# Second feed-forward of a two-layer kernel: dense experts on three batches, sorted tiles on five

**Profiler page.** The page is one execution under the profiler, slowest core; times in us unless marked ns, Lnnn a source line. Parts: engine busy times, 40 slices in busy tenths (PEclk is TensorE's granted clock), DMA queues, the critical chain, the costliest instruction groups (busy, mean ns, idle before and its releaser), DMA issues.

```text
span 297.5 us, 6260 instructions
## 1 busy us (share of the span) xinstructions
PE 277.2 (93%) x2157; PEld 238.8 (80%) x2157; DVE 190.9 (64%) x607; ACT 166.4 (56%) x354; POOL 96.2 (32%) x144
## 2 busy tenths in 40 slices
PE   1999998899999999999999999997899999999996
PEld 0477876688877887898988897787679889999986
DVE  2797969488899998347757587636857722432106
ACT  2494349878867668323543643869326632566470
POOL 1167005558856433010651131100101710155520
PEclk9999999999999999999999999999999999999999
DMA  7693100089900000270000000000000157911132
GB/s 183 220 307 21 3 0 2 1 235 227 181 9 2 1 2 0 48 275 2 0 2 0 0 3 0 3 0 0 2 1 2 54 178 207 295 41 40 35 99 71
DMA packets 20431, 20.49 MB, mean 69 GB/s; under 512 B 2002, under 2 KB 14954, under 8 KB 20401
## 3 DMA queue, kind: packets, MB, share of 16 engines
q1 hardware_dynamic: 18992, 18.09, 21.7%
q0 software_dynamic: 1120, 1.88, 3.1%
q10 hardware_dynamic: 288, 0.13, 0.2%
HBM read 15.86 MB, written 4.24 MB: 68 GB/s over the span
## 4 chain that ended last, share of the span: by engine, by line
PE 69%; DVE 17%; issue 5%; POOL 4%; DMA 2%; ACT 2%; SPq 0%; DVEq 0%; POOLq 0%
PE bank L1258 12%; PE bank L1437 10%; PE bank L1231 7%; PE bank L1232 7%; PE bank L1233 7%; PE bank L1425 5%; PE bank L1418 5%; DVE xhat_sb L914 3%; PE bank L1216 3%; DVE sum_sb L851 3%; PE bank L1176 3%; POOL p_sb L649 2%; PE bank L1187 2%; DMA ctx_tok_sb<-in_ctx 2%; DVE negmax_sb L840 2%
## 5 line engine op out<-in xcount | busy, mean ns | idle before, releaser
L792 ACT ACTIVATE hT_sb<-bank,cols_sb 128x512 f32<-128x512 f32 x72 | 48.6, 688 | 53.1 <-PE bank L1233 52.6
L649 POOL TENSOR_TENSOR p_sb<-p_sb,recip_sb 128x480 f32<-128x480 f32 x32 | 31.6, 987 | 45.5 <-DVE recip_sb L854 45.5
L1153 DVE SCALAR_TENSOR_TENSOR x_sb<-bank,wts_sb,x_sb 128x128 f32<-128x128 f32 x96 | 27.1, 343 | 26.6 <-PE bank L1437 17.0
L1258 PEld LDWEIGHTS bank<-we_sb,hT_sb 128*128 128x128 f32 x320 | 37.1, 192 | 1.2 <-issue 0.5
L1258 PE MATMUL bank<-we_sb,hT_sb 128*128 128x128 f32 x320 | 37.9, 276 | 0.0
L701 POOL TENSOR_TENSOR rstd_sb<-veps_sb,minus_half_sb 128x4 f32<-128x4 f32 (+1 forms) x11 | 11.0, 998 | 66.1 <-DVE veps_sb L906 65.8
L1437 PE MATMUL bank<-w_sb,hT_sb 128*128 128x128 f32 x256 | 31.5, 276 | 0.0
L1437 PEld LDWEIGHTS bank<-w_sb,hT_sb 128*128 128x128 f32 x256 | 30.4, 192 | 1.2 <-issue 0.4
L802 ACT ACTIVATE p_sb<-bank,bias_t_sb 128x128 f32<-128x128 f32 x60 | 17.0, 370 | 16.3 <-PE bank L1418 16.3
L692 POOL DMA_INDIRECT ys_hbm<-w_kv_sb,targets_sb x15 | 14.4, 957 | 30.8 <-DVE w_kv_sb L823 30.5
L1187 PE MATMUL bank<-ident_sb,p_sb 128*120 128x128 f32 x128 | 19.7, 280 | 2.7 <-POOL p_sb L649 2.4
(11 more groups left out here) (217 smaller groups left out, 608.3 us busy)
## 6 DMA issues: line engine op xcount, KB each, us to landing
xs_hbm<-col_rows_sb SPq DMA_DIRECT2D x1, 2145.0 KB, 17.8
we_sb<-in_L_ffn_We SPq DMA_DIRECT2D x1, 2048.0 KB, 8.8
w_sb<-in_L_ffn_We SPq DMA_DIRECT2D x8, 256.0 KB, 3.6
w_after_sb<-in_L_ffn_We SPq DMA_DIRECT2D x7, 256.0 KB, 4.2
w_kv_sb<-in_L_xattn_w_kv SPq DMA_DIRECT2D x2, 512.0 KB, 6.7
w_sb<-in_L_ffn_w SPq DMA_DIRECT2D x1, 1024.0 KB, 9.9
w_kv_sb<-xs_hbm SPq DMA_DIRECT2D x15, 65.0 KB, 3.4
x_sb<-in_x SPq DMA_DIRECT2D x1, 512.0 KB, 7.1
```

The lines of the kernel that those rows point to most:

```text
L649: nc.gpsimd.tensor_tensor(p0[j % 4], p0[j % 4], recip0[:, j % 2, :].unsqueeze(2) .broadcast_to([128, HG, SK]), ALU.mult).then_inc(probs_re ...
L792: nc.scalar.activation(hT[:, u % 2, c, :], ps(item)[:, :], ACT.Relu if n == 1 else ACT.Silu, bias=cols[:, col:col + 1]).then_inc(read(item ...
L1153: last = nc.vector.scalar_tensor_tensor(out=x[:, b, :], in0=ps(key)[:, C * i:C * (i + 1)], scalar=w, in1=x[:, b, :], op0=ALU.mult, op1=ALU ...
L1258: last = nc.tensor.matmul(ps(key)[:, C * i:C * (i + 1)], hT[:, unit_at[(n, p, e)] % 2, c, 128 * i:128 * (i + 1)], we2[:, e, c, :], start=( ...
```

**Timings so far.**

| what | value |
|---|---|
| median of three runs (298.64, 299.18, 299.67) | 299.18 us |
| span of the profiled execution, first to last instruction | 297.5 us |
| TensorE (PE) busy | 277.2 us, 93% |
| VectorE (DVE), ScalarE (ACT), GpSimd (POOL) busy | 64%, 56%, 32% |
| one `up` matmul of 512 columns (chain of waits) | 0.23 us |
| one `gT` transposition of a group of four tiles (chain of waits) | 0.44 us |
| one page of 128 rows, from issue to landing | 3.4 us |
| last tile's `dnt` ends (chain of waits) | 281.99 us |
| output product of half 1's attention (`o1`) starts on PE | 207.93 us |
| VectorE copies the transposed probabilities (`pT1`) for it | 207.13 to 207.82 us |
| wait of PE ahead of half 0's bias product (`b2`), for VectorE's copy of the weights | 1.40 us, until 213.70 us |

**Reference program.**

```python
logits = relu(xf @ Wr1 + br1) @ Wr2 + br2
gates = softmax(logits)
tg, ti = top_k(gates, 2)
tg = softmax(tg / 2)
out = silu(xf @ Ws1 + bs1) @ Ws2 + bs2            # shared expert, every token
for e in range(8):                                # 128 -> 512 -> 128
    h = silu(xf @ We1[e] + be1[e]) @ We2[e] + be2[e]
    out = out + sum(tg * (ti == e))[:, None] * h
x = x + tanh(g_ffn[1]) * out
```

**Modification.** Batch 3 goes from the dense experts to the sorted tiles. The shared expert still takes it with half 0. A dense unit of half 0 has `up` matmuls of 384 columns and three `part` items. The sorted part has 5 batches and 17 tiles (`2 * 5 + 7`) where it had 4 and 15. Batch 3's rows are ranked alone in `("rank", 0)` and sent by `("scatter", 0)` while half 1 is still in its attention; `("rank", 1)` and four scatter items of two indirect transfers each follow where the one ranking and its four scatter items stood. The tiles' first-layer weights have 16 places, and tile 16 takes that of tile 0. `comb` adds ten products where it added eight.

```diff
-    TILES = 2 * HALF // 128 + E - 1
+    DENSE = 3
+    SB = B - DENSE
+    SROWS = SB * TOK
+    TILES = 2 * SROWS // 128 + E - 1
...
+    W1_SLOTS = 16
...
+    def batches_of(n, p, e):
+
+        if n == 3 and e < E:
+            return range(DENSE)
+        return range(HB * p, HB * (p + 1))
+
     def parts_of(unit):
-        return [("part", *unit, i) for i in range(HB)]
+        return [("part", *unit, i) for i in range(len(batches_of(*unit)))]
...
-    scatters = [("scatter", i) for i in range(HB)]
+    scatters = [("scatter", i) for i in range(1, SB)]
     rest = [[("stats", 2, 1)], sum(rest, []), [("xhat", 2, 1)], [("xT", 2, 1)], [("q1", 1)],
-            [("s1", 1), ("s1exp", 1)], [("top", 3, 0), ("tau", 0)], [("hot", 3, 0), ("weights", 3, 0)], [("pT1", 1)],
+            [("s1", 1), ("s1exp", 1)], [("top", 3, 0), ("tau", 0)], [("hot", 3, 0), ("weights", 3, 0)],
+            [("rank", 0), ("pT1", 1), ("scatter", 0)],
             [("o1", 1), ("stats", 3, 1)],
...
-            [("rank",), *scatters],
+            [("rank", 1), *scatters],
...
             for k in range(2):
-                sp.wait_ge(scattered[k], 16 * (HB - 1))
+                sp.wait_ge(scattered[k], 16 * (SB - 1))
             load_w1(range(0, TG))
             for k in range(2):
-                sp.wait_ge(scattered[k], 16 * HB)
+                sp.wait_ge(scattered[k], 16 * SB)
...
-                    for i in range(HB):
-                        b = HB + i
+                    for i in range(SB):
+                        b = DENSE + i
                         for k in range(2):
                             last = nc.vector.scalar_tensor_tensor(out=x[:, b, :], in0=y_of[:, k, i, :],
...
-                    last = product(dst[:, :], parts["w1" if n == 1 else "we1"][1:], xn_parts, slice(at, at + 128),
-                                   slice(HALF * p, HALF * (p + 1)))
+                    width = TOK * len(batches_of(n, p, e))
+                    last = product(dst[:, 0:width], parts["w1" if n == 1 else "we1"][1:], xn_parts,
+                                   slice(at, at + 128), slice(HALF * p, HALF * p + width))
                 elif kind == "rank":
...
+                    early = HB - DENSE
+                    first_b, end_b = (0, early) if item[1] == 0 else (early, SB + 1)
```

More of the change, by code:

```diff
@@ L43, in flamingo_kernel @@
     SLOTS = TILES * 128
-    PAGES = HALF // 128
+    PAGES = SROWS // 128
     RING = 3
     CW = C + 2
-    FREE = 1 + 2 * HALF
+    FREE = 1 + 2 * SROWS
+    W1_SLOTS = 16
     def group_tiles(g):
@@ L307, in flamingo_kernel @@
         xnT = sb("xnT", [C, N])
-        w_q = sb("w_q", [C, INNER])
-        w_kv = sb("w_kv", [C, 2 * INNER])
-        w_out = sb("w_out", [128, CH, C])
+        w_wide = sb("w_wide", [128, 3 * INNER + CH * C])
+        w_q = w_wide[:, 0:INNER]
+        w_kv = w_wide[:, INNER:3 * INNER]
+        w_out = w_wide[:, 3 * INNER:].rearrange("p (k c) -> p k c", c=C)
         w1 = sb("w1", [C, E, HID0])
@@ L394, in flamingo_kernel @@
         filled = sb("filled", [128, PAGES])
-        sel = sb("sel", [128, HB + 1, E], BF16)
+        sel = sb("sel", [128, SB + 1, E], BF16)
         more = sb("more", [128, E, PAGES])
@@ L399, in flamingo_kernel @@
         start_of = sb("start_of", [128, E])
[L400 to L403, removed]
+        slot_of = sb("slot_of", [128, SB, E])
+        slot_k = sb("slot_k", [128, 2, SB, E])
+        slot_f = sb("slot_f", [128, 2, SB])
+        slots = sb("slots", [128, 2, SB], I32)
         targets = sb("targets", [128, TILES], I32)
@@ L416, in flamingo_kernel @@
         bias_t = sb("bias_t", [128, HC1, TILES])
-        comb_w = sb("comb_w", [128, HB, 2])
+        comb_w = sb("comb_w", [128, SB, 2])
         hT = sb("hT", [128, 2, HC1, HALF])
@@ L430, in w1_tile @@
             per = E * HID0 // HID1
+            j = j % W1_SLOTS
             if j < per:
@@ L435, in w1_tile @@
             return w1_after[:, HID1 * (j - 2 * per):HID1 * (j - 2 * per + 1)]
-        x_rows_wide = w_kv[:, 0:TILES * CW].rearrange("p (j c) -> p j c", c=CW)
+        x_rows_wide = w_wide[:, INNER:INNER + TILES * CW].rearrange("p (j c) -> p j c", c=CW)
         x_rows = x_rows_wide[:, :, 0:C]
-        y_of = w_q[:, :].rearrange("p (k b c) -> p k b c", k=2, c=C)
+        y_of = w_wide[:, 0:2 * SB * C].rearrange("p (k b c) -> p k b c", k=2, c=C)
         xsT = pT0_all[:].rearrange("p r h q -> p r (h q)")
@@ L442, in flamingo_kernel @@
             .rearrange("p (r c q) -> p r c q", r=RING, q=128)
-        xs_hbm = nc.dram_tensor("xs_hbm", (E * HALF + 128, CW), F32).ap()
+        xs_hbm = nc.dram_tensor("xs_hbm", (E * SROWS + 128, CW), F32).ap()
         ys_hbm = nc.dram_tensor("ys_hbm", (FREE + SLOTS, C), F32).ap()
@@ L508, in half_of @@
             return slice(HB * p, HB * (p + 1))
+        final_of = {b: n + 1 for n, b in enumerate([*range(DENSE, B), *range(DENSE)])}
         def bcast_rows(src, rows):
@@ L554, in _ @@
             load(xs_hbm.rearrange("(j s) c -> s j c", s=64),
-                 zero_rows.unsqueeze(1).broadcast_to([64, E * HALF // 64 + 2, CW]), "xs_clear")
+                 zero_rows.unsqueeze(1).broadcast_to([64, E * SROWS // 64 + 2, CW]), "xs_clear")
             wait_full(sp, ("s0", STEPS - 1))
@@ L572, in load_w1 @@
                 for j in js:
+                    if j >= W1_SLOTS:
+                        wait_full(sp, ("upt", j - W1_SLOTS))
                     e = sp.snap(e_regs[j], min_val=0, max_val=E - 1)
@@ L591, in _ @@
             for k in range(2):
-                at = HALF * k + 1
-                sp.dma_start(y_of[:, k], ys_hbm[at:at + HALF, :].rearrange("(i p) c -> p i c", p=128)) \
+                at = SROWS * k + 1
+                sp.dma_start(y_of[:, k], ys_hbm[at:at + SROWS, :].rearrange("(i p) c -> p i c", p=128)) \
                     .then_inc(gathered, 16)
-            for i, b in enumerate([*range(HB, B), *range(0, HB, 2)]):
-                sp.wait_ge(x_ready, i + 1 if b >= HB else HB + b + 1)
+            for b in [*range(DENSE, B), *range(0, DENSE, 2)]:
+                sp.wait_ge(x_ready, final_of[b])
                 sp.dma_start(out[b], x[:, b, :]).then_inc(stored, 16)
@@ L668, in _ @@
                         nc.gpsimd.memset(filled[:, m:m + 1], 128.0 * m).then_inc(tables_ready, 1)
-                    nc.gpsimd.memset(sel[:, HB, :], 0.0).then_inc(tables_ready, 1)
-                    for b in range(HB):
-                        nc.gpsimd.iota(xhat_wide[:, HB + b, C:C + 1], [[0, 1]], base=1 + 128 * b, channel_multiplier=1,
+                    nc.gpsimd.memset(sel[:, SB, :], 0.0).then_inc(tables_ready, 1)
+                    for b in range(SB):
+                        nc.gpsimd.iota(xhat_wide[:, DENSE + b, C:C + 1], [[0, 1]], base=1 + 128 * b, channel_multiplier=1,
                                        allow_small_or_imprecise_dtypes=True).then_inc(tables_ready, 1)
@@ L676, in _ @@
                     i = item[1]
+                    pool.wait_ge(slots_ready, 1 if i < HB - DENSE else 2)
                     if i == 0:
-                        pool.wait_ge(slots_ready, 1)
                         pool.wait_ge(loaded["xs_clear"], 16)
@@ L685, in _ @@
                                 ap=slots[:, k, i:i + 1].bitcast(U32), axis=0),
-                            in_=xhat_wide[:, HB + i, :], in_offset=None).then_inc(scattered[k], 16)
+                            in_=xhat_wide[:, DENSE + i, :], in_offset=None).then_inc(scattered[k], 16)
                 elif item[0] == "dnt":
@@ L791, in _ @@
                         col = (ROW_BE1 + e * HC1 if e < E else ROW_BS1) + c
-                    nc.scalar.activation(hT[:, u % 2, c, :], ps(item)[:, :], ACT.Relu if n == 1 else ACT.Silu,
+                    width = TOK * len(batches_of(n, p, e))
+                    nc.scalar.activation(hT[:, u % 2, c, 0:width], ps(item)[:, 0:width], ACT.Relu if n == 1 else ACT.Silu,
                                          bias=cols[:, col:col + 1]).then_inc(read(item), 1)
@@ L804, in _ @@
                     last.then_inc(read(item), 1)
-            for b in range(1, HB, 2):
-                act.wait_ge(x_ready, HB + b + 1)
+            for b in range(1, DENSE, 2):
+                act.wait_ge(x_ready, final_of[b])
                 act.dma_start(out[b], x[:, b, :]).then_inc(stored, 16)
@@ L991, in _ @@
                     link(last)
-                    if n == 3 and p == 1:
-                        dve.wait_ge(tables_ready, 2 + TILES + PAGES + 1 + HB + 1)
+                    if n == 3:
+                        if p == 0:
+                            dve.wait_ge(tables_ready, 2 + TILES + PAGES + 1 + SB + 1)
+                        bs = slice(max(bs.start, DENSE), bs.stop)
                         link(nc.vector.tensor_scalar(xhat_wide[:, bs, C + 1], top_atf[:, bs, 1], 1.0, None, ALU.add))
-                        nc.vector.tensor_tensor(sel[:, 0:HB, :], hot[:, 0, bs], hot[:, 1, bs], ALU.add) \
-                            .then_inc(sel_ready, 1)
```

(52 more changed lines are left out.)

**Effect.** Slower: a run takes 0.82% more time than it did.

| | before | after |
|---|---|---|
| median | 299.19 us (12 runs, 298.64 to 301.46) | 303.32 us (12 runs, 299.85 to 307.67) |
| ratio, 95% interval | | 1.0082 [1.0053, 1.0111], slower |
| profiled execution, its span | 297.5 us | 300.2 us, 298.2 us |
| TensorE busy | 277.2 us | 270.5 us |

A ratio leaves out executions more than 1.5% above the shortest of the same kernel, here four of the twelve after (305.85 to 307.67 us, mean granted clock 0.968 to 0.971), so it says less than the two medians. The other eight lie between 299.85 and 303.61 us, and the profiled one is among the shortest: read its rows as a good case.

What follows compares the result with a forecast made beforehand. TensorE was taken as barely full, with the chain of routing, scatters and page loads taking back its gain. Terms: -4.0 (second transposition) + 3.8 (two more tiles) + 0.4 us (tail), called no change: 299.4 us, 8 in 10 between 297.0 and 301.6.

Steps and rivals of the forecast that it cites:

- Shorter units bring nothing: Dense units: by TensorE's work alone 8 us gained, but the chain of routing, scatters and page loads takes it back.
- Attention's output product 0.4 us later: Batch 3's slots stand on VectorE ahead of the copy this product waits for: about +0.4 us there.
- ranking 2 us sooner: After the bias product: the ranking, held before by VectorE's routing, starts 2 us sooner than at 227.75 us.
- second transposition at about 252 us: Sorted tiles: the second transposition, at 255.78 us before, waits for its pages at about 252 us, 4 us gained.
- from the ranking on, eight scatters and the pages take as long as before: Ranking to tiles: unchanged duration, last page of the first four landing at about 249 us, of the second at 254.
- The tail: At the end VectorE waits for returned rows: ten products for eight cost 0.7 us, three additions for four return 0.3.
- The way to slower: The ranking starts no sooner, VectorE and exposed waits eating the 2 us: 301.2 us; chance of slower 0.35.

**Why the prediction was wrong.**

The main cause of the slowdown, 1.0082 [1.0053, 1.0111], is that the tiles' pages, which had landed about 2 us ahead of TensorE, now land when it wants them or later, so every late page goes into the time. With the tiles reading zeros, neither these pages nor the weights waiting for a scatter, and all other work as it was, the ratio is 1.0015 [0.9998, 1.0031]: 0.0067 x 299.2 = 2.0 of the 2.5 us. With throwaway matmuls in TensorE's waits, each later group's pages issued ahead of its weights and the first weights ahead of the last scatters, everything computed, the kernel took 298.49 us against 299.20 us before, ratio 0.9980 [0.9963, 0.9997]; with the throwaway matmuls alone it was 1.0055 [1.0021, 1.0088]. The profiled execution of the changed kernel, one of its shortest at 300.2 us, shows no wait for a page; two other traces do (2.5 us in all in an execution of 304.78 us with the throwaway matmuls, 0.6 us in one of 303.94 us with the up products put back to 512 columns).

- **Shorter units bring nothing: right.** The forecast put about 8 us of TensorE work against a chain that takes it back. TensorE's waits in that part grew from 3.2 to 6.9 us, and 27 throwaway matmuls (6.2 us) put into them cost no time: 300.95 us.
- **Attention's output product 0.4 us later, ranking 2 us sooner, second transposition at about 252 us: near in time** in the profiled execution, with 0.23 us (208.16 for 207.93), 1.99 us (225.76 for 227.75) and 251.31 us. For the last of these luck has a part: the forecast had TensorE wait for its pages there, and it did not wait, having come about 1.8 us later by a fallen clock. The 4.5 us gained there went into two tiles more: the last tile's copy started at 281.84 us, where it was 282.03, and VectorE's last addition ended at 295.40 us, where it was 295.39.
- **The step that failed: "from the ranking on, eight scatters and the pages take as long as before".** They took longer, and not always alike. In the profiled execution itself the starts of the eight scatters spread over 10.51 us where it was 9.45, so that from the ranking to the first page's issue it was 16.1 us for 15.2; in the other traces with the pages tied to the scatters they spread over 10.5 to 11.7 us. And a landing time read from one trace is not fixed: with the throwaway matmuls in the waits, one execution's last scatter took 6.15 us to land, its pages followed, TensorE waited 1.61 and 0.60 us, and the execution took 304.78 us. Before the change about 2 us of slack left room for such delays; the forecast spent the slack and priced its loss at nothing, where the runs show about 2.0 us. Of the Trainium skill, "DMA: Bandwidth & Descriptors", section "Issuing engines are not separate DMA queues", says that transfers started by different engines run on the same 16 DMA engines and interleave. The trace agrees: the scatter of 6.15 us, issued by GpSimd, went out amid 1 MB of weights that SyncE issued from 238.07 us on. But with the up products put back to 512 columns the last scatter also went out amid 1 MB of weights and landed in 3.89 us, so the weights alone don't explain the 6.15 us.
- **The clock was left out.** The forecast took TensorE at full speed. In the profiled execution the clock fell to a mean of 0.64 of full speed in 236 to 240 us behind new waits, and 24 matmuls took 4.50 us for 2.68. Most of it probably went into time in which TensorE would else have waited: by their issue plus 3.4 us the last pages of the first two groups landed at 246.9 and 252.1 us, no sooner than it would have come. That is argued, not shown. For the ratio it is the smaller part: throwaway matmuls in the waits alone gave 1.0055 [1.0021, 1.0088], which overlaps the interval of the change, and on top of the pages of zeros 0.9982 [0.9960, 1.0005] for 1.0015 [0.9998, 1.0031]. Its share, about 1 us by the last two medians (300.13 and 299.09 us), is not shown beyond the intervals.
- **The tail: about the right size, by luck.** Forecast was 0.4 us on VectorE. That came to nothing: the returned rows came 0.3 us later and two products more cost 0.65 us, but one addition fewer and a wait of 0.61 us for TensorE that was gone gave it back. But seven stores on SyncE for six made the span 0.7 us longer; with five of the eight on SyncE's queue and three on ScalarE's, one trace had the end 2.0 us after the last addition, where it was 2.8 us.
- The forecast of no change, 299.4 us, is about what the kernel takes when waits are filled and pages are zeros or come ahead of the weights (299.09 and 298.49 us), which is not the kernel that was forecast. The way to slower that it named, the ranking no sooner, was not the one that came.

What stays open: how the 2 us of late pages divide between slow scatters and pages that stand behind weights, since one run changed both orders; why the eight scatters take 1 us longer even where each lands as fast (a median of 2.3 us from issue to landing, 2.4 us before; on GpSimd the changed kernel waits for the slots ahead of every batch's scatters, where it waited once, and no run took that out); and what makes the clock fall where TensorE hadn't waited.

**What to carry to other kernels.**

Work taken from the engine that hides a chain is worth only the slack that the chain had, and once that is gone the chain's own spread from run to run is added to the time: read slack from the trace as a reserve, not as a gain to be taken. Before shortening such work, shorten the chain: put small transfers that something waits for ahead of large ones that nothing waits for yet. When the median of a change is off by more than its profiled execution shows, look at the spread and the clock of all executions before explaining the one trace.

**What the hardware showed that was not expected.**

- Behind the same wait the clock fell in some executions and not in others: in 208 to 216 us, behind the wait for the attention's output product, it was 1.00 in the profiled execution of the changed kernel, 0.56 and 0.59 with the up products at 512 columns, 0.74 and 0.83 with the tiles reading zeros. The wait was 2.8, 3.1 and 2.8 us. Of 26 executions of kernels whose trace has this wait at 2.8 us (the changed kernel, its tiles reading zeros, its stores moved) eight had a mean clock of 0.968 to 0.973; of seven with the up products at 512 columns none was under 0.985, and of 30 with throwaway matmuls in the waits none under 0.989.
- Of the Trainium skill, "TensorE: Matmul & The Clock Gate", section "HAM oscillation — how this bites in real kernels", describes waits for transfers between stretches of matmuls that let the clock fall. With the waits filled the trace agrees: behind waits of 1.61 and 0.60 us for pages the clock was 0.65 in 256 to 260 us. With the waits filled and pages of zeros it also fell, to 0.57 in 236 to 240 us, behind 4 us in which TensorE was busy throughout.
- Useless work can be part of what makes a kernel steadier: with 6.2 us of throwaway matmuls alone ten executions lie within 5.51 us (299.27 to 304.78), with the loads in another order as well ten executions lie within 1.90 us (297.46 to 299.36), while the eight of the changed kernel that the ratio uses lie within 3.76 us (299.85 to 303.61).
